# Graph and attention stages in one block, with the graph's last turns interleaved with the first attention turn

**Profiler page.** How to read it: one execution, slowest core, us unless ns; L and a number is a source line. 1 busy time by engine, 2 the same in 40 slices (tenths; PEclk the granted TensorE clock), 3 DMA queues, 4 the chain that set the end, 5 groups by cost and what they waited for, 6 DMA issues and landing times. The chain is left out here.

```text
span 882.9 us, 15507 instructions
## 1 busy us (share of the span) xinstructions
PE 780.6 (88%) x4964; PEld 570.7 (65%) x4964; DVE 497.3 (56%) x1018; ACT 482.4 (55%) x773; POOL 372.4 (42%) x622
## 2 busy tenths in 40 slices
PE   5989999999973459999999999999874899999997
PEld 3878788887851234655665666656542688888886
DVE  1278888888875345666666556555313544444432
ACT  1334444544440236777777777777662655555553
POOL 0157667666664364555555555554200222112210
PEclk9989999999995679999999999999987899999999
DMA  8601221212100067666666777776710000000001
GB/s 258 207 22 50 84 84 50 88 47 86 56 13 0 15 105 121 108 110 114 113 109 110 116 113 113 112 113 113 121 23 0 1 22 15 24 25 25 13 25 48
DMA packets 68460, 65.57 MB, mean 74 GB/s; under 512 B 10688, under 2 KB 67648, under 8 KB 68416
## 3 DMA queue, kind: packets, MB, share of 16 engines
q1 hardware_dynamic: 67088, 64.86, 36.0%
q10 hardware_dynamic: 1328, 0.16, 0.1%
HBM read 48.09 MB, written 16.78 MB: 73 GB/s over the span
## 5 line engine op out<-in xcount | busy, mean ns | idle before, releaser
L935 ACT ACTIVATE probsT<-ps 128x1024 f32<-128x1024 f32 x128 | 130.8, 1022 | 49.1 <-PE ps L1175 49.0
L1433 DVE TENSOR_TENSOR hidden_low<-hidden,hidden_high 128x512 fp32r<-128x512 f32 x64 | 46.1, 720 | 102.8 <-ACT hidden_high L1379 102.8
L1039 DVE TENSOR_REDUCE neg_max<-ps 128x4 bf16<-128x344 f32 x128 | 64.2, 512 | 60.1 <-PE ps L1143 59.2
L1175 PE MATMUL ps<-q_stack,k_stack 97*128 97x256 bf16 x512 | 80.0, 280 | 11.9 <-ACT probsT L935 5.7
L1175 PEld LDWEIGHTS ps<-q_stack,k_stack 97*128 97x128 bf16 x512 | 43.2, 99 | 69.5 <-issue 31.0
L1376 ACT ACTIVATE hidden<-ps,b_fc 128x512 f32<-128x512 f32 x64 | 44.2, 690 | 71.5 <-PE ps L1509 71.5
L1187 PE MATMUL ps<-probsT,v_ones 128*32 128x256 f32 x1024 | 69.4, 389 | 9.2 <-ACT probsT L935 9.1
L393 POOL TENSOR_TENSOR scores<-scores,row_max 128x640 f32<-128x640 f32 x32 | 40.7, 1272 | 79.1 <-DVE row_max L480 79.1
L1122 PE MATMUL ps<-w_qkv,x1T 128*128 128x512 f32 x128 | 67.7, 657 | 2.6 <-DVE rest L1046 1.5
L610 PE MATMUL ps<-x_res,w_q 128*128 (+1 forms) x256 | 65.6, 402 | 0.0
L1327 POOL TENSOR_TENSOR var_eps_f<-mean_var_f,ln_eps 128x4 f32<-128x4 f32 x8 | 2.4, 305 | 140.8 <-DVE mean_var_f L1405 140.8
(11 more groups left out here) (167 smaller groups left out, 1847.5 us busy)
## 6 DMA issues: line engine op xcount, KB each, us to landing
parts_dram<-parts SPq DMA_DIRECT2D x96, 128.0 KB
q_stack<-parts_dram SPq DMA_DIRECT2D x96, 128.0 KB, 4.4
adj<-in_adj SPq DMA_DIRECT2D x16, 440.0 KB, 4.2
k_stack<-parts_dram SPq DMA_DIRECT2D x16, 384.0 KB, 8.2
xT<-in_xT SPq DMA_DIRECT2D x16, 256.0 KB, 3.0
x_in<-in_x SPq DMA_DIRECT2D x16, 256.0 KB, 2.6
k_stack<-parts_dram SPq DMA_DIRECT2D x16, 256.0 KB, 9.0
out_x<-result SPq DMA_DIRECT2D x16, 256.0 KB, 2.1
```

What stands on the lines that cost most here:

```text
L935: nc.scalar.activation(probsT[:, s % 4, :], ps[:, 6:8, :].rearrange("p a n -> p (a n)"), ACT.Exp).then_inc(exp_made, 1)
L1039: nc.vector.tensor_reduce(places[:, :, k], ps[:, 3 + n % 2, 0:4 * KP].rearrange("p (a g) -> p a g", a=4), AX_X, ALU.max, negate=True).then ...
L1175: mm = nc.tensor.matmul(ps[:, 6 + j, kt * N:(kt + 1) * N], k_stack[:, par, place, kt * P:(kt + 1) * P], q_stack[:, par, place, :], start=T ...
L1433: nc.vector.tensor_tensor(hidden_parts[1][:, s % SLOTS, :], hidden[:, s % RAW, :], hidden_parts[0][:, s % SLOTS, :], ALU.subtract).then_in ...
```

**Old kernel.**

| | us |
|---|---|
| median of 3 runs | 883.65 |
| the profiled execution's own time | 884.65 |
| span in the profile | 882.9 |
| TensorE busy | 780.6 (88%) |
| VectorE busy | 497.3 (56%) |
| ScalarE busy | 482.4 (55%) |
| GpSimd busy | 372.4 (42%) |

**Reference program.**

```python
# graph layer
self_feat = concat(x, where(x.sum(-1) == 0, 0, cond)) @ W_self.T + b_self
for d in range(2):                                # two directions of the mask
    aff = einsum(q_d(self_feat), k_d(self_feat[:, :20])) / 4      # 16 heads, 20 keys
    w = softmax(where(cond_adj > 0, aff, NEG) + label_bias)
    output += (w @ self_feat[:, :20]) @ Wout[d] + bout[d]
x = x + relu(output)
# attention layer
x1 = ln(x) * (scale1 + 1) + shift1
q, k, v = split(x1 @ mat_qkv_w.T + bias)
scores = (l2norm(q) * exp(min(scale_mul, log(100)))) @ l2norm(k).T
x = x + (softmax(scores) @ v @ proj_w.T + proj_b) * gamma1
# feed-forward layer
x2 = ln(x) * (scale2 + 1) + shift2
x = x + (gelu(x2 @ fc1_w.T + fc1_b) @ fc2_w.T + fc2_b) * gamma2
```

**Change tried.** The graph and the attention stage become one block, `graph_and_attention`. Buffers of the attention stage that are needed before the graph's are free move to the outer scope. The block between them goes. The graph's last turn (its batches 14 and 15) and attention's first turn are written out together on every engine, and the last full graph turn makes the norm of batch 0. Attention then starts at its second turn. Its PSUM banks move: queries and keys to 2 and 3, row maxima to 4 and 1, values to 0. `qkn` shares the buffer `squares`. The row of ones in `k_stack`, a memset on GpSimd, becomes a DMA from a small buffer; the memset of `v_ones` covers half of it. The functions of the graph stage are moved and renamed but compute what they did. The diff is cut to its core.

```diff
-def turns(turn, eng, stages):
+def turns(turn, eng, stages, first=0, last=B):
...
-    for i in range(5):
+    for i in range(first, 5):
         peeled(i)
     with eng.Fori(0, (B - 6) // 2) as i:
         turn(*(i * 2 + 5 - back for back in range(stages)), 1)
         turn(*(i * 2 + 6 - back for back in range(stages)), 0)
-    for i in range(B - 1, B + stages - 1):
+    for i in range(B - 1, last):
         peeled(i)
...
+        stats = alloc(top, "stats", [P, T, 6])
...
+                    nc.gpsimd.memset(ones_b[:], 1.0).then_inc(chain, 1)
+                    nc.gpsimd.memset(three_halves[:], 1.5).then_inc(chain, 1)
...
+                    nc.gpsimd.tensor_scalar(row_head[:], head_of_row[:], 1.0 / 3.0, 0.0, ALU.mult, ALU.add).then_inc(consts_set, 1)
...
         with ExitStack() as attention:
-            attention_block(nc, attention, t, alloc, sems, ps, dict(
-                x_res=x_res, ident=ident, ident_b=ident_b, neg_half=neg_half, ln_eps=ln_eps, zero=zero, w_qkv=w_qkv, w_proj=w_proj, ada=ada,
-                bias_qk=bias_qk, b_v=b_v, b_proj=b_proj, head_scale=head_scale, late_weights=late_weights, LATE=LATE,
-                head_of_row=head_of_row, place_offset=place_offset))
+            graph_and_attention(nc, attention, t, alloc, sems, ps, g, graph_buffers)
...
+    qkn = squares
...
-    MAX_BANK = 4
-    SIDE = 5
+    QK_BANK, PV_BANK, SIDE, COLS = 2, 0, 5, 6
+    ROW_BANKS = (4, 1)
+    MAX_BANK = ROW_BANKS[1]
...
+        turns(graph_turn, sp, 3)
...
+        sp.wait_ge(x_made, B - 2)
+        sp.dma_start(x_in[:, 1], t["x"][(B - 1) * N:B * N, :].rearrange("(t p) f -> p t f", p=P)).then_inc(x_arrived[1], 16)
+        put_part(0, 0, 0, high_made)
+        put_part(0, 0, 1, mid_made)
+        sp.wait_ge(x_made, B)
+        sp.dma_start(k_stack[KROWS:KROWS + 1].rearrange("o a h n -> o (a h n)").rearrange("o (p e) -> o p e", p=P),
+                     ones_b[:]).then_inc(key_ones_in, 16)
+        turns(turn, sp, 4, first=1, last=B + 3)
...
+            if isinstance(f, int) and f == B - 1:
+                norm_root(pool, nc, 0, mean_var, g, var_eps, rstd, mv_made, eps_made, rstd_made)
...
-        norm_root(pool, nc, 0, mean_var, g, var_eps, rstd, mv_made, eps_made, rstd_made)
-        nc.gpsimd.tensor_scalar(row_head[:], head_of_row[:], 1.0 / 3.0, 0.0, ALU.mult, ALU.add).then_inc(row_head_set, 1)
-        nc.gpsimd.memset(three_halves[:], 1.5).then_inc(row_head_set, 1)
-        nc.gpsimd.memset(v_ones[:], 1.0).then_inc(ones_set, 1)
-        pool.wait_ge(ones_set, 1)
-        nc.gpsimd.memset(k_stack[KROWS:KROWS + 1], 1.0).then_inc(ones_set, 1)
-        pool.wait_ge(ones_set, 2)
-        pool.wait_ge(row_head_set, 2)
...
+        shift(B - 1, 1, 0)
+        norm_root(pool, nc, 1, mean_var, g, var_eps, rstd, mv_made, eps_made, rstd_made)
+        shift(B - 1, 1, 1)
+        normalise(B - 1, 1, 0)
+        normalise(B - 1, 1, 1)
+        roots(0)
+        pool.wait_ge(x_made, B)
+        nc.gpsimd.memset(v_ones[:, :, :, :, HD:2 * HD], 1.0).then_inc(ones_set, 1)
+        blocks_of_pairs(0, 0)
+        low_part(0, 0, 0)
+        low_part(0, 0, 1)
+        turns(turn, pool, 4, first=1, last=B + 3)
...
-            ge(act, ss_made, T * f)
+            ge(act, qkt_mm, 2 * f)
...
-        shift_scale(0, 0)
-        turns(turn, act, 4)
+
+        act.wait_ge(ada_out, 6 * C2)
+        shift_scale(0, 0, QK_BANK + 1)
+        take_weights(B - 2, 0)
+        exponentials(B - 1, 1, 0)
+        take_weights(B - 2, 1)
+        square(0, 0)
+        exponentials(B - 1, 1, 1)
+        take_values(B - 1, 1)
+        take_weights(B - 1, 0)
+        square(0, 1)
+        shift_scale(1, 1)
+        take_weights(B - 1, 1)
+        high(0, 0)
+        mid(0, 0)
+        turns(turn, act, 4, first=1, last=B + 3)
...
+        def moments(n):
+            dve.wait_ge(x_made, n + 1)
+            norm_stats(nc, x_res, n, stats, stats_made)
+            dve.wait_ge(stats_made, T * (n + 1))
+            norm_moments(nc, stats, mean_var, mv_made)
...
+            if isinstance(f, int) and f == B - 1:
+                moments(0)
...
+            if isinstance(f, int) and f == B - 1:
+                normalise(0)
...
-        norm_stats(nc, x_res, 0, stats, stats_made)
-        dve.wait_ge(stats_made, T)
-        norm_moments(nc, stats, mean_var, mv_made)
-        normalise(0)
-        dve.wait_ge(g["late_weights"], g["LATE"])
-        for k in range(C2):
-            nc.vector.tensor_scalar(b_gated[:, k, :], ada[:, k, :], b_proj[:, k:k + 1], None, ALU.mult).then_inc(gated_bias, 1)
...
+        graph_scores(B - 1, 1, 0)
+        moments(1)
+        graph_scores(B - 1, 1, 1)
+        sums(B - 1, 1, 0)
+        take_qk(0, 0)
+        sums(B - 1, 1, 1)
+        sum_squares(0, 0)
+        normalise(1)
+        take_output(B - 2)
+        take_qk(0, 1)
+        sum_squares(0, 1)
+        first_guess(0)
+        graph_residual(B - 2, 0)
+        unit_qk(0)
+        take_output(B - 1)
+        graph_residual(B - 1, 1)
+        dve.wait_ge(x_made, B)
+        dve.wait_ge(g["late_weights"], g["LATE"])
+        for k in range(C2):
+            nc.vector.tensor_scalar(b_gated[:, k, :], ada[:, k, :], b_proj[:, k:k + 1], None, ALU.mult).then_inc(gated_bias, 1)
+        rests(0, 0)
+        turns(turn, dve, 4, first=1, last=B + 3)
...
-        pe.wait_ge(g["late_weights"], g["LATE"])
...
+                if isinstance(b, int) and b == 0:
+                    pe.wait_ge(mixT_made, C2 * B)
...
-                pe.wait_ge(ones_set, 2)
+                pe.wait_ge(key_ones_in, 16)
+                pe.wait_ge(wT_out, 2 * B)
...
+            if isinstance(c, int) and c == 0 and hg == 0:
+                pe.wait_ge(x_made, B)
...
-        norm_transposed(0)
-        turns(turn, pe, 4)
+
+        raw_scores(B - 1, 1, 0)
+        pe.wait_ge(q_out, 2 * C2 * B)
+        norm_transposed(0, QK_BANK + 1)
+        weights_of(B - 2, 0, 0)
+        pe.wait_ge(x_made, B - 2)
+        raw_scores(B - 1, 1, 1)
+        pe.wait_ge(g["late_weights"], g["LATE"])
+        weights_of(B - 2, 0, 1)
+        make_qk(0, 0, 0)
+        values_transposed(B - 1, 0)
+        pe.wait_ge(vt_mm, 2 * B - 1)
+        graph_channels(B - 2, 0, B)
+        weights_of(B - 1, 1, 0)
+        make_qk(0, 0, 1)
+        values_transposed(B - 1, 1)
+        graph_tokens(B - 2, B)
+        pe.wait_ge(aff_out, 2 * T * B)
+        norm_transposed(1)
+        weights_of(B - 1, 1, 1)
+        graph_channels(B - 1, 1, B)
+        graph_tokens(B - 1, B)
+        split_qk(0, None)
+        turns(turn, pe, 4, first=1, last=B + 3)
```

More of the change, by code:

```diff
@@ L45 @@
 KROWS = NSLOT * SLOT
+HH = T * 2 * H
+E2 = T * 2 * M
 Q_PARTS = (0, 0, 0, 1, 1, 2)
@@ new lines, in norm_moments, with norm_root @@
+def norm_moments(nc, stats, mean_var, mv_made):
+    for tt in range(T):
+        nc.vector.bn_aggr(mean_var[:, tt, :], stats[:, tt, :]).then_inc(mv_made, 1)
+def norm_root(pool, nc, b, mean_var, g, var_eps, rstd, mv_made, eps_made, rstd_made):
+    pool.wait_ge(mv_made, T * (b + 1))
+    nc.gpsimd.tensor_tensor(var_eps[:], mean_var[:, :, 1], g["ln_eps"][:, 0:T], ALU.add).then_inc(eps_made, 1)
+    pool.wait_ge(eps_made, b + 1)
+    nc.gpsimd.tensor_tensor(rstd[:], var_eps[:], g["neg_half"][:, 0:T], ALU.pow).then_inc(rstd_made, 1)
@@ L383, in turn, with max_row, put_part, get_stacks @@
                              ).then_inc(x_arrived[1 - par], 16)
-        turns(turn, sp, 3)
+        turns(graph_turn, sp, 3)
+        def max_row(b, par, i):
+            sp.wait_ge(m_out, 2 * b + i + 1)
+            sp.dma_start(q_stack[KROWS:KROWS + 1, par, HT * i:HT * (i + 1)], neg_maxT[:, i, :]).then_inc(m_row_in[i], 16)
+        def put_part(n, par, part, made):
+            for w in range(2):
+                sp.wait_ge(made, 2 * n + w + 1)
+                sp.dma_start(parts_dram[w, :, part], parts[:, par, w, part]).then_inc(parts_out, 16)
+        def get_stacks(n, par):
+            sp.wait_ge(parts_out, 6 * 16 * (n + 1))
+            ge(sp, st_mm, n * 8 - 8)
+            def rows(stack, at, n):
+                return stack[at * SLOT:(at + n) * SLOT, par].rearrange("p (h c) n -> p h (c n)", c=C2)
+            def whole(w, part, n):
+                return parts_dram[w, :, part:part + n].rearrange("h a d x -> (a d) h x")
+            for slot, part in enumerate(Q_PARTS):
+                sp.dma_start(rows(q_stack, slot, 1), whole(0, part, 1)).then_inc(stack_in, 16)
+            for slot, n in ((0, 3), (3, 2), (5, 1)):
+                sp.dma_start(rows(k_stack, slot, n), whole(1, 0, n)).then_inc(stack_in, 16)
+        def turn(f, b, c, d, par):
+            if c is not None:
+                max_row(c, par, 1)
+            if b is not None:
+                put_part(b, 1 - par, 2, low_made)
+                get_stacks(b, 1 - par)
+                max_row(b, 1 - par, 0)
+            if f is not None:
+                ge(sp, stack_in, f * (9 * 16))
+                put_part(f, par, 0, high_made)
+                put_part(f, par, 1, mid_made)
```

(133 more changed lines are left out.)

603 lines of the change are left out of this document (230 added, 373 removed).

**Outcome.** New time over old: 0.9696, so faster.

The changed kernel takes 857.37 us (median of 4 runs, 856.42 to 858.19); the kernel before takes 884.39 us (median of 4, 879.73 to 888.37). The ratio is 0.9696, with a 95% interval of 0.9647 to 0.9745. The profiled execution has a span of 855.6 us, against 882.9.

What follows compares the result with a forecast made beforehand. VectorE's list was taken to bound the shared drain: 19.4 us of work, 5.04 us of waiting and about 4.5 us of rest give 29 us instead of 55.9, saving 27 us. Predicted 857 us, range 849 to 865.

Steps and rivals of the forecast that it cites:

- The new length of the stretch: Graph drain into attention fill: 55.9 us becomes 29 us, second attention turn near 280 instead of 307, 27 us saved.
- 19.4 us of VectorE's work: In the shared drain: VectorE's 27.8 us of work less the 8.4 us that go with the key-row memset.
- waiting for GpSimd's Newton steps: In the shared drain: 5.04 us in which VectorE waits for these steps, still ahead of the unit vectors.
- other waits: In the shared drain: about 4.5 us for last transposes, copies and rests and for unhidden waits between engines.
- VectorE's list as the bound: In the shared drain, inputs there by 251: VectorE's list is its own bound, 19.4 us of work plus 5.04 us waiting.
- possible second bound: TensorE in the new drain: 26 us of work in 29 us, partly priced at half clock; probably not the bound.
- The memset: Key row made by DMA: GpSimd's 6.95 us memset and 8.4 us of VectorE's time go; normalisation pair 9.14 us, steady 0.73.
- The steady turns: Later attention turns: they keep their order; moved PSUM banks and the shared buffer put no new wait last.
- the strongest case against: New banks or shared buffer add 2 us of waiting to each of some 15 attention turns, ending at 887 us.

**Why the forecast time held, and what its sum left out.**

The main cause of the gain is that the drain of the graph stage and the first pass of attention, two chains that wait most of the time, now run at the same time. With everything else of the change kept (one block, no barrier, the key row by DMA, the short memset behind the Newton steps), but the two stages in sequence on every engine, the kernel took 877.31 us; interleaved it took 857.37 us. That is 19.9 us of the 27.0 (22 by the ratios to the kernel before, 0.9943 and 0.9696). Part of it comes by way of TensorE's clock, which the interleaving keeps up.

- **The new length of the stretch.** In the kernel before it is 56 us from the first work of the graph's last turn, at 251 us in the trace, to attention's second turn. The forecast for the new order was 29 us: 19.4 us of VectorE's work, 5.04 us of waiting for GpSimd's Newton steps and 4.5 us of other waits, so that the second attention turn begins near 280. It began at 280.14. VectorE's work measured 20.5 us and the wait 4.4, which leaves 4.2 for the rest. That the work came so near is in part luck: 2.3 us that the forecast left out came on top (below), while the statistics of attention's first batch, 1.0 us that it counted, now run at 247 to 248, ahead of the stretch.
- **VectorE's list as the bound.** The forecast took the length of the new stretch from VectorE's work and waits alone. With the output and residual of the graph's last batch moved ahead of the unit vectors, into the wait for the Newton steps, the idle time there fell from 4.43 to 0.38 us and the last part of the shared drain became 1.6 us shorter in the trace (12.6 instead of 14.2). So in the traces this list and its wait did set the end; the totals (855.99 and 857.37 us) are too close to show it. TensorE, which the forecast held for a possible second bound with 26 us of work in the 29, was busy 18.1 us of them, mostly at full clock.
- **The memset.** The forecast was that 8.4 us of VectorE's time go with the memset of the key row. In the old order the DMA alone brought 877.93 us, a ratio of 0.9920 to 0.9962 to the kernel before, 3 to 7 us: the pair of normalisations fell from 9.14 to 2.52 us, not to 0.73, as the memset of v_ones still held it. The shared drain did not get all 8.4 us either: its two pairs of normalisations and the gated bias, all `tensor_scalar` beside work on GpSimd, took 1.75, 1.36 and 1.02 us. With the two stages in sequence, where nothing ran on GpSimd beside them, they took 0.73, 0.73 and 0.37, 2.3 us less in all.
- **Who holds whom.** The Trainium skill (SBUF — State Buffer, section "Who interferes with whom") has VectorE and GpSimd share one pair of SBUF ports, which `tensor_scalar` can take in a two-port mode and a `tensor_tensor` with two SBUF inputs needs only against a GpSimd instruction that reads SBUF. The traces agree: pairs of `tensor_scalar` from SBUF took 9.14 us beside memsets of 1.80 and 6.95 us, 2.52 beside one of 1.80 and 1.02 beside one of 0.95, while a `tensor_tensor` of two SBUF inputs took its usual 1.23 us beside a memset, and batch statistics their usual 0.74 us.
- **TensorE's clock was not counted.** In sequence the granted clock is 0.50 to 0.83 between 270 and 300; interleaved it is 1.00 until 270. With unread matmuls that keep TensorE at full clock the sequential kernel took 865.86 us instead of 877.31; the same kind of work left the interleaved kernel at 857.10 us. So 11.4 us, over half of what interleaving brings, can also be had by keeping the clock up. What interleaving is worth with such work in both orders is 8.8 us by the medians, 10.4 us by the traced stretch and 12 us by the ratios to the kernel before (0.9813 and 0.9678). The forecast came out right without this term because it took the old stretch, slow clock included, from the trace, and the new one from VectorE's list. The new one came out this near because the clock stayed full until 270, which was not forecast and is luck in part: in another run, with the same instructions until then, it was 0.62 between 251 and 260, and VectorE got to the seed of the Newton roots 2.4 us later (270.88 instead of 268.50).
- **The steady turns.** No new wait was forecast from the moved PSUM banks and the shared buffer; 2 us more in each attention turn was the strongest case against. From the second attention turn to the end it took 575.5 us, and 575.8 before; in the traces of two variants with the same banks and buffers (the last output moved ahead, the unread matmuls added) it took 576.1 and 577.4 us. Those 2 us in each turn are not there.
- **The barrier** was no term of the sum. VectorE stood 0.33 us at it, and the medians with it (877.93 us, the key row by DMA) and without it, still in sequence (877.31 us), agree.

What stays open is the exact split between clock and overlap. For the unread matmuls in the sequential kernel the traces give 6.3 us from the graph's last query matmuls to attention's second turn and 3.6 us behind it, the medians 11.4 us for the whole kernel. Another 2.7 us between those two traces lie ahead of all added work, and whether the medians hold a part of them is not known; each of these medians has 4 runs.

**What to carry to other kernels.**

Where one stage drains and the next fills, take each engine's busy time over the whole stretch: here the busiest list and the waits inside its chain added up to half of the stretch, and writing both stages' lists into one order gained nearly all of the other half. Removing the barrier without reordering gained nothing measurable. Keep long memsets off GpSimd there: one of 6.95 us, with one of 1.80 ahead of it, held VectorE's normalisations for 9.14 us in the old order, and in the new one it cost 5.4 us, because GpSimd's own next work came 6.4 us later. TensorE's clock fell in this stretch too (0.50 to 0.83), so part of what the overlap brought came by way of faster matmuls: keeping the clock up brought 11.4 us in sequence and nothing measurable once the stages were interleaved. The two are not to be added up as separate gains.

**What was not expected of the hardware.**

- A memset of one partition by 8192 bf16 took 6.95 us on GpSimd, one of 128 partitions by 2048 fp32 took 1.80 us: 0.85 and 0.88 ns for each element of a partition. The one partition is no cheaper. The same row came by a DMA from a buffer of 128 by 64, whose memset took 0.15 us.
- The granted clock fell to 0.62 in one run and stayed at 1.00 in another at 251 to 260, with the same list of instructions and TensorE busy 6.35 and 6.28 us of 9. At 20 to 40 us it was 0.91 in five of the nine traces and 1.00 in four, with TensorE busy 19.22 us in all of them, and the latter reached the graph's last query matmuls 0.7 to 3.1 us earlier.
- Matmuls that nobody reads, put in gaps of TensorE, made the sequential kernel 11.4 us faster; with the gaps overfilled (12.2 us of them ahead of transposes whose input was ready some 5 us earlier) nothing was left of it (876.64 us).
